# Order of TensorE's work inside a unit of attention: the values' half block between the two score pairs

### What is the reference?

```python
def proj(W, b):
    return (jnp.einsum('bld,ed->ble', x, W) + b).reshape(B, L, H, hd)
q = proj(Wq, bq)
k = proj(Wk, bk)
v = proj(Wv, bv)
scores = jnp.einsum('bqhd,bkhd->bhqk', q, k) / scale
bias = _alibi_bias(L, H)
scores = scores + bias[None, :, None, :]
attn = jax.nn.softmax(scores, axis=-1)
out = jnp.einsum('bhqk,bkhd->bqhd', attn, v).reshape(B, L, D)
return jnp.einsum('bld,ed->ble', out, Wo) + bo
```

### What was edited?

The values' half block between the two pairs.

The loop over n issues, for each half n of a unit, one matmul for the maximum (`max_half`) and one for the exponents (`exp_half`). Before, the unit's half block of the values came behind both. Now it is issued after the pair of n = 0 and ahead of the pair of n = 1. The whole blocks (unit 5, and the first two units of the very last half) stay where they were, and so does the own work.

```diff
                                 max_half(mb, mh, mk, n)
                             wait_bank((b, h, "exp", 2 * k + n))
                             exp_half(b, h, k, n)
+                            if n == 0 and k < 4 and not (last and h == HALVES - 1):
+                                if h > 0:
+                                    weigh_values(b, h - 1, KT - 2 + k // 2, k % 2)
+                                elif not first:
+                                    weigh_values(tb, HALVES - 1, KT - 2 + k // 2, k % 2)
+                            if n == 0 and k > 5:
+                                weigh_values(b, h, (k - 4) // 2, k % 2)
                         if last and h == HALVES - 1 and k < 2:
                             weigh_values(b, h - 1, KT - 2 + k, None)
-                        elif h > 0 and k < 4 and not (last and h == HALVES - 1):
-                            weigh_values(b, h - 1, KT - 2 + k // 2, k % 2)
-                        elif h == 0 and k < 4 and not first:
-                            weigh_values(tb, HALVES - 1, KT - 2 + k // 2, k % 2)
                         if k == 5:
                             weigh_values(b, h, 0, None)
-                        if k > 5:
-                            weigh_values(b, h, (k - 4) // 2, k % 2)
```

### What does the profiler show before the change?

The page is one execution under the profiler, slowest core; times in us unless marked ns, Lnnn a source line. Parts: engine busy times, 40 slices in busy tenths (PEclk is TensorE's granted clock), DMA queues, the critical chain, the costliest instruction groups (busy, mean ns, idle before and its releaser), DMA issues.

```text
span 718.8 us, 15859 instructions
## 1 busy us (share of the span) xinstructions
PE 658.4 (92%) x6205; PEld 179.3 (25%) x6205; DVE 645.6 (90%) x829; ACT 608.5 (85%) x1137; POOL 223.3 (31%) x370
## 2 busy tenths in 40 slices
PE   8888899999999999999999999999999999999931
PEld 2222222222222232222222232222122222222220
DVE  5489799999999999999999999999999999994287
ACT  5578799998999989999999999899899989899800
POOL 4941613020012516350241416441240113511413
PEclk9879999999999999999999999999999999999965
DMA  4164003343041103442052002342053000000401
GB/s 92 33 168 97 16 17 104 105 121 73 17 90 54 46 2 105 127 111 61 16 119 75 25 21 86 104 105 61 16 119 83 17 16 12 7 17 17 125 23 29
DMA packets 35735, 45.53 MB, mean 63 GB/s; under 512 B 7775, under 2 KB 17894, under 8 KB 35661
## 3 DMA queue, kind: packets, MB, share of 16 engines
q1 hardware_dynamic: 35084, 44.38, 22.9%
q10 hardware_dynamic: 576, 0.14, 0.1%
HBM read 21.77 MB, written 22.74 MB: 62 GB/s over the span
## 4 chain that ended last, share of the span: by engine, by line
DVE 58%; PE 35%; POOL 3%; issue 2%; ACT 2%; DMA 1%; POOLq 0%; SPq 0%; DVEq 0%; ACTq 0%
DVE neg_max L1004 50%; PE psum L635 14%; PE psum L579 12%; PE psum L618 2%; PE psum L652 2%; PE psum L672 1%; ACT probs L955 1%; PE psum L692 1%; DVE stats L1050 1%; DVE amax L1073 1%; PE psum L700 1%; POOL res L1504 1%; PE psum L661 1%; PE psum L722 0%; DVE denom L1023 0%
## 5 line engine op out<-in xcount | busy, mean ns | idle before, releaser
L955 ACT ACTIVATE probs<-psum 128x512 f32<-128x512 f32 x1024 | 549.6, 602 | 40.1 <-PE psum L618 29.2
L1004 DVE TENSOR_REDUCE neg_max<-psum 128x1 f32<-128x1024 f32 x488 | 563.6, 1215 | 21.6 <-PE psum L579 20.3
L635 PE MATMUL psum<-probs,v_stage 128*32 128x256 f32 (+1 forms) x3808 | 321.9, 410 | 0.7 <-ACT probs L955 0.6
L579 PE MATMUL psum<-k_stack,q_stack 51*128 51x512 bf16 x976 | 297.8, 385 | 26.5 <-DVE neg_max L1004 19.5
L618 PE MATMUL psum<-q_stack,k_stack 53*128 53x512 bf16 x1024 | 314.9, 386 | 0.2
L635 PEld LDWEIGHTS psum<-probs,v_stage 128*32 128x32 f32 x3808 | 75.1, 108 | 194.4 <-ACT probs L955 162.0
L579 PEld LDWEIGHTS psum<-k_stack,q_stack 51*128 51x128 bf16 x976 | 54.7, 94 | 249.1 <-DVE neg_max L1004 198.6
L1359 POOL TENSOR_TENSOR shift_parts<-neg_max,zeros 128x16 bf16<-128x16 f32 x31 | 6.9, 222 | 337.1 <-DVE neg_max L1004 336.9
L618 PEld LDWEIGHTS psum<-q_stack,k_stack 53*128 53x128 bf16 x1024 | 61.6, 94 | 21.0 <-ACT probs L955 16.8
L1387 POOL TENSOR_TENSOR v_stage<-v_full,bias_all 128x32 f32<-128x32 f32 x128 | 27.5, 257 | 0.0
L868 ACT ACTIVATE rest<-psum 128x1024 bf16<-128x1024 bf16 (+2 forms) x6 | 4.4, 740 | 26.0 <-PE psum L683 26.0
(11 more groups left out here) (123 smaller groups left out, 363.1 us busy)
## 6 DMA issues: line engine op xcount, KB each, us to landing
head_outputs<-heads_sb SPq DMA_DIRECT2D x32, 256.0 KB, 2.0
q_stack<-query_rows SPq DMA_DIRECT2D x30, 192.0 KB, 3.9
k_stack<-key_rows_scratch SPq DMA_DIRECT2D x30, 192.0 KB, 4.9
query_rows<-q_parts SPq DMA_DIRECT2D x18, 256.0 KB
key_rows_scratch<-k_parts SPq DMA_DIRECT2D x18, 256.0 KB
x_res<-in_x SPq DMA_DIRECT2D x4, 512.0 KB, 6.5
xT<-in_xt SPq DMA_DIRECT2D x3, 512.0 KB, 3.6
numer<-head_outputs SPq DMA_DIRECT2D x3, 512.0 KB, 4.7
```

The costliest lines, as they stand in the source:

```text
L579: mm = nc.tensor.matmul(max_slot(k)[:, kh, :], q_stack[rows, slot, head // 2, q0:q0 + 128], k_stack[rows, slot, head // 2, kh * 512:(kh + ...
L635: mm = nc.tensor.matmul(head_sum[32 * head:32 * head + VW, cols], v_stage[:, slot, kt, head, :], probs[:, HPS * (kt // 2) + head, kt % 2, ...
L955: nc.scalar.activation(probs[:, k, n, :], ring(b, h, "exp", 2 * k + n), ACT.Exp)\
L1004: nc.vector.tensor_reduce(neg_max[:, h % 2, column:column + 1], max_slot(k), op=ALU.max, axis=AX.XY, negate=True).then_inc(max_taken, 1)
```

### What were the times without the change?

| | before |
|---|---|
| median of 3 runs | 720.07 us (719.05 to 720.25) |
| the profiled execution's own time | 720.56 us |
| its span, first to last instruction | 718.8 us |
| TensorE (PE) busy | 658.4 us, 92% |
| VectorE (DVE) busy | 645.6 us, 90% |
| ScalarE (ACT) busy | 608.5 us, 85% |
| GpSimd (POOL) busy | 223.3 us, 31% |
| mean granted TensorE clock | 0.962 of full speed |

### What was predicted before the run?

The prediction took VectorE's maximum reduction as the bound, with TensorE close behind. 427 units at 0.16 us make 68 us, less 22 us taken back: +46 us, 766 us, range 742 to 788.

### What happened to the run time?

Slower: a run takes 9.3% more time than it did.

The changed kernel took 787.69 us (median of 4 runs, 787.23 to 787.81) against 719.74 us before in the same comparison: ratio 1.0928, 95% interval 1.0893 to 1.0963, or 68 us more.

What follows compares the result with a forecast made beforehand.

Steps and rivals of the forecast that it cites:

- What bounds the kernel: VectorE's maximum reduction, 1.13 us each in a row, sets the pace; TensorE nearly keeps it at 1.11 us.
- The main cause: Refilling one of two maximum slots grows from 0.60 to 1.26 us, no longer hidden under the other slot's reduction: 68 us.
- The size of one round: One maximum slot's reduction, refill and hand-overs: 2.57 us for two units, 1.29 a unit in place of 1.13.
- the take-back of 22 us: On VectorE, 0.08 us a unit of other work and waits can fall into the new gaps: 22 us off.
- The strongest way to the other side: TensorE is the real limit, its sum unchanged, and ScalarE's exponents arrive more evenly: about 715 us; faster 0.06.

### Why was the prediction right in its mechanism and its range, and 22 us short in its point?

**What bounds the kernel: right.** The prediction said that VectorE's maximum reduction sets the pace, with TensorE just behind. Before, VectorE was busy 98% of 300 to 400 us, and five reductions in a row took 5.72 us; they start 1.13 us apart, and the last takes 1.22. With the reduction halved and nothing else changed the kernel took only 707.91 us, 2% less: TensorE, at 1.11 us a unit, comes next. VectorE then makes up 5% of the chain that ended last, TensorE 45% and ScalarE 33%.

**The main cause: right, and shown.** The changed kernel took 787.69 us against 719.74 because refilling a maximum slot now takes longer than the reduction of the other slot can hide. The maxima have two slots. A slot's round is its reduction plus its refill, and the refill holds everything that TensorE issues between the slot's first and second half. With the values' half block in between, the second half starts 0.89 us behind the first in place of 0.23, and the round grew to 2.59 us for two units, where two reductions in a row take 2.25. VectorE stood still 47.4 us more before its reductions, and these filled 21.1 us more, since one that is followed by a gap takes 1.22 us and not 1.13. Two runs tie it to the slot. With the block moved in the even units alone (7 of the 14), all of them on one slot, the kernel took 779.93 us, and in the odd units alone, on the other slot, 781.96 us: 59 and 61 us for half of the moves each, where the whole change costs 68. A cost that each move has by itself would give 34. And with the reduction cut from 1.22 to 0.69 us, so that reduction, refill and hand-overs (some 2.0 us) fit into two TensorE periods of 1.11 again, the same reordering cost 16.8 us in place of 68.

**The size of one round: right.** 2.57 us was forecast from the pieces (1.22 reduction, 0.03 to the first half, 1.26 refill, 0.06 to the next reduction); the trace shows 2.59 and 2.60.

**The step that failed: the take-back of 22 us.** The prediction counted 427 moved units (the kernel has 422 among the 488 reductions), and at 0.16 us each that made 68 us. From that it took 22 us, in the belief that VectorE's other work (statistics, amax, scales) would fall into the new gaps. It came to 766 us where 787.69 was measured. No row gave the 22 us. The line it leans on was also read a little short: 98 reductions that start within 118.6 us have 97 intervals, 1.22 us each and not 1.21.

By the start times of the reductions the loop got 69.2 us longer, so next to nothing was taken back on balance. Some of it was: eight halves of a batch have 3.7 us or more of other VectorE work, and they lost 1.6 us each, the 22 others 2.5. That makes some 7 us in place of 22.

What makes up for these 7 us is less certain. By the reductions, unit 6 takes 14.5 us of the loss and the 13 other moved units 55.3, which is 0.14 us for each of 391 moves. Behind unit 5 lies a whole block of the values, 1.00 us, and behind that the change puts unit 6's half block ahead of its second half. VectorE then gets no scores for the time of one and a half blocks, and stands still 19.2 us in all before the reductions of unit 6, where it was 5.0. That costs 0.47 us a time in place of 0.16, or 14.5 - 31 x 0.16 = 9.5 us more, a term that the prediction did not have. On TensorE the same loss shows no such peak: from one unit's first half to the next it grew 68.5 us in all, but 1.9 us for unit 6, 6.5 for unit 3 and 6.4 for unit 7. So the extra term is one way to count, and how the sum splits between the units stays open. That the bare sum of 68 us came out is luck in part: a take-back and something of its size against it cancel. And with 787.69 us the range, which ended at 788, held by 0.3 us.

Whether it would help to put unit 6 alone back was not tried with the whole reduction. In the kernel with only the odd units moved, unit 6's reductions lost 0.8 us and unit 7's 16.9, so the wait would probably move on to unit 7. VectorE and TensorE at this place, in the changed kernel (line 1005 is the reduction, line 579 the scores, line 635 the values):

```profile
408.90 1.06 PE L635 MATMUL psum<-probs,v_stage 128*32 128x512 f32 x8
409.90 0.39 PE L579 MATMUL psum<-k_stack,q_stack 51*128 51x512 bf16 x1
...
410.22 0.64 PE L635 MATMUL psum<-probs,v_stage 128*32 128x256 f32 x8
...
410.79 0.39 PE L579 MATMUL psum<-k_stack,q_stack 51*128 51x512 bf16 x1
...
411.21 1.22 DVE L1005 TENSOR_REDUCE neg_max<-psum 128x1 f32<-128x1024 f32 x1 [0.81 <-PE psum L579]
```

**The strongest way to the other side: wrong.** It said that TensorE's sum of work is the real limit, that this sum doesn't change, and that ScalarE's exponents would come more evenly, for 715 us. The first half is true only where VectorE is out of the way: with the halved reduction both orders run at 1.11 us a unit in the steady stretch. The second is not: ScalarE's waits for its scores rose from 29.2 to 86.6 us, and with the halved reduction, where the order slowed the kernel by only 2.4%, still from 20.2 to 36.0.

**What stays open.** The 16.8 us that the order costs with the halved reduction. They arise around the units 4 to 7, by a late pair in unit 5 (13.7 us later in all on TensorE) and by ScalarE's wait in unit 6 (9.9 us). With the values of unit 6 put behind both pairs again that kernel took 722.16 us and with those of unit 3 720.50, against 724.73: for the most part the waits moved to the next unit. How much of the 68 us has this source when the reduction is whole was not separated; the intervals of the reductions account for all of it in either case.

The Trainium skill, "Perfetto Trace Analysis", Optimization Strategy, says that the same gap repeated over a stretch, on the engine that should be saturated, can mean that there isn't enough SBUF or PSUM for the next tile. The trace has such a gap: in the changed kernel VectorE stands still 0.24 us before the reduction at 403.19 us and again before the one at 405.79, once in each round of 2.6 us. Here the gap came with the order of the matmuls, with the slots left as they were; a kernel with a third slot was not run. The Trainium skill, "TensorE: Matmul & The Clock Gate", Part 3, says that matmuls start and end strictly in program order, even those that run side by side. Here too: the second half of the scores, which needs no wait of its own, starts at 403.90, behind the block that began at 403.33, and not 0.23 us behind its first half at 403.01.

### What carries over to other kernels?

Where an engine drains PSUM slots that TensorE refills, take one slot's round (drain + hand-over + everything that TensorE issues from the first to the last matmul of the refill) and divide it by the number of slots; if that is over the drainer's own period, the reordering costs the difference, even if TensorE's sum of work is the same. Keep the matmuls of one refill together and put other work behind them. One slow slot is enough to set the pace of all, and spare time elsewhere should not be counted as a rebate before the trace shows where it lies.

### What did the hardware show that was not expected?

Moving half of the blocks cost 59 and 61 us, the whole 68: the cost of the second half was only some 8 us. And ending VectorE's bound by halving its largest work, 1.22 to 0.69 us a reduction, brought just 2%: in the steady stretch VectorE had needed 1.13 us a unit and TensorE 1.11. The two lengths also give an estimate of the reduction's price from PSUM: 1.22 us for 1024 elements and 0.69 us for 512 make about 1.03 ns an element and 0.16 us besides, if the time is a straight line between the two.
